# Attention with a quantised feed-forward: x and the weight units are turned by transposing DMAs of fp16 row halves

**Trace summary.** One profiled execution on the slowest core, in us unless ns is written; L12 is line 12 of the kernel. 1 busy time (PEld: TensorE's weight loads), 2 busy tenths in 40 slices (PEclk: granted clock), 3 DMA queues, 4 the chain that ended last, 5 costly groups with the idle time before them and its releaser, 6 DMA issues.

```text
span 1114.9 us, 21810 instructions
## 1 busy us (share of the span) xinstructions
PE 1058.9 (95%) x7643; PEld 627.5 (56%) x7643; DVE 912.5 (82%) x1631; ACT 486.0 (44%) x836; POOL 452.7 (41%) x594
## 2 busy tenths in 40 slices
PE   3799999999999977999999999999999999999997
PEld 3677777777787743444444444444444444444443
DVE  6888888888888858788788788888878878888864
ACT  5466666565666644334334333333433433343211
POOL 4466676666767633232223223323222322332211
PEclk9999999999999998999999999999999999999999
DMA  6111111111111002222322322322232232232230
GB/s 206 40 58 38 56 38 56 38 58 38 56 38 56 11 1 42 49 55 50 69 61 45 71 64 45 69 64 46 55 65 59 45 71 64 45 71 64 46 60 31
DMA packets 141201, 60.96 MB, mean 55 GB/s; under 512 B 125275, under 2 KB 127579, under 8 KB 141173
## 3 DMA queue, kind: packets, MB, share of 16 engines
q1 hardware_dynamic: 140453, 60.50, 22.1%
q10 hardware_dynamic: 720, 0.09, 0.1%
HBM read 21.71 MB, written 8.39 MB: 27 GB/s over the span
## 4 chain that ended last, share of the span: by engine, by line
PE 59%; DVE 2%; ACT 1%; POOL 1%; issue 1%; DMA 0%; POOLq 0%; SPq 0%; DVEq 0%; ACTq 0%
PE down_ps L1430 20%; PE up_ps L1396 19%; PE gate_ps L1396 19%; DMA hTl<-h_l 0%; DVE h_neg L1297 0%; ACT squares L1158 0%; ACT z L1164 0%; DVE z_x L1253 0%; POOL h_q L1126 0%; DVE h_x L1285 0%; DVE h_x L1291 0%; ACT h_abs L1187 0%; POOL f_rstd L1113 0%; ACT h_h L1193 0%; ACT row L1154 0%
## 5 line engine op out<-in xcount | busy, mean ns | idle before, releaser
L1126 POOL TENSOR_TENSOR h_q<-h_neg,h_nscale 128x768 f32<-128x768 f32 x64 | 103.1, 1612 | 341.4 <-DVE h_neg L1297 341.4
L1396 PE MATMUL gate_ps<-Fh,zTh 128*128 128x512 f16 (+1 forms) x384 | 139.3, 363 | 3.5 <-ACT silu L1181 2.3
L1396 PE MATMUL up_ps<-Fh,zTh 128*128 128x512 f16 (+1 forms) x384 | 139.4, 363 | 2.2 <-DVE h L1274 2.2
L1430 PE MATMUL down_ps<-Fh,hTh 128*128 128x512 f16 x352 | 134.9, 383 | 4.9 <-DMA hTl<-h_l 4.1
L1396 PE MATMUL up_ps<-Fl,zTh 128*128 128x512 f16 (+1 forms) x384 | 139.4, 363 | 0.0
L1396 PE MATMUL up_ps<-Fh,zTl 128*128 128x512 f16 (+1 forms) x384 | 139.4, 363 | 0.0
L1396 PE MATMUL gate_ps<-Fh,zTl 128*128 128x512 f16 (+1 forms) x384 | 139.3, 363 | 0.0
L1396 PE MATMUL gate_ps<-Fl,zTh 128*128 128x512 f16 (+1 forms) x384 | 139.3, 363 | 0.0
L1274 DVE SCALAR_TENSOR_TENSOR h<-up_ps,silu 128x512 f32<-128x512 f32 (+1 forms) x96 | 62.1, 647 | 92.1 <-PE up_ps L1396 91.2
L1430 PE MATMUL down_ps<-Fl,hTh 128*128 128x512 f16 x352 | 134.8, 383 | 0.0
L1430 PE MATMUL down_ps<-Fh,hTl 128*128 128x512 f16 x352 | 134.5, 382 | 0.0
(11 more groups left out here) (194 smaller groups left out, 2691.9 us busy)
## 6 DMA issues: line engine op xcount, KB each, us to landing
w_raw<-in_units SPq DMA_DIRECT2D x33, 256.0 KB, 2.8
X<-in_x SPq DMA_DIRECT2D x32, 256.0 KB, 2.7
out_x<-X SPq DMA_DIRECT2D x32, 256.0 KB, 2.3
X<-in_Wk SPq DMA_DIRECT2D x2, 512.0 KB, 8.1
X<-in_Wq SPq DMA_DIRECT2D x2, 512.0 KB, 9.9
X<-in_Wv SPq DMA_DIRECT2D x1, 1024.0 KB, 10.7
X<-in_Wo SPq DMA_DIRECT2D x1, 1024.0 KB, 11.0
zTh<-z_h SPq DMA_TRANSPOSE x31, 2.4
```

The lines of the kernel that those rows point to most:

```text
L1126: nc.gpsimd.tensor_tensor(blocks(h_q[:, halves[i]]), blocks(h_neg[:, halves[i]]), block_scalars(h_nscale[:, half_blocks[i]], half_blocks[i ...
L1396: last = nc.tensor.matmul(dst[:, 0:width(c)].rearrange("p (u n) -> p u n", n=P), x[:, a, at], w[:, units + first:units + first + count, k, :],
L1430: last = nc.tensor.matmul(down_ps[:], x[:, a, at], K[y][:, w], start=(i == 0 and n == 0), stop=(i == NT - 1 and n == 2))
```

**Old kernel.**

- time, median of 3: 1119.19 us (1118.18 to 1120.01)
- profiled execution: 1116.66 us, its span 1114.9 us
- busy over the span: PE 1058.9 us (95%), DVE 912.5 (82%), ACT 486.0 (44%), POOL 452.7 (41%)
- busy in 250 to 300 us (attention): PE 48.98 of 50.00 us, DVE 44.09, ACT 30.49, POOL 34.95; granted TensorE clock 1.00
- x_low (L617), 100 to 340 us: 22 runs, 692 ns each, 3.0 us idle before them in all
- weight_low (L647), same stretch: 22 runs, 681 ns each, no idle before them
- exp of half 0 (L437) of the next tile: starts at 311.73 us
- transposing DMA of 128x512 fp16 (zTl<-z_l, feed-forward): holds SyncE's queue 1.27 us (median of 31), lands 2.5 us after issue

**Reference program.**

```python
x = x + tanh(g_xattn[0]) * attention(layernorm(x), ctx, mask, Wq, Wk, Wv, Wo)   # 16 heads of 32, 77 keys
x = x + tanh(g_ffn[0]) * ffn(layernorm(x), w_gate, w_up, w_down)                # inner size 1408
# ffn: silu(x @ gate.T) * (x @ up.T) @ down.T; x, hidden and weights are quantised and dequantised
# in blocks of 16 to FP4 values first
```

**Change tried.** TensorE no longer transposes `xn` (from tile 2 on) and `w_q` (units 0 to 31). ScalarE and VectorE cut the high and the low half in row layout, from `xn` and `w_q` in SBUF, into one pair of buffers for x and one pair for the weight (`x_h`, `x_l`, `w_h`, `w_l`, which lie in the still unused `zTh` and `zTl`). SyncE then issues one transposing DMA for each half, to `xTh`, `xTl`, `Fh` and `Fl`: in step t those of x of tile t+2, then those of unit t. A new split into a row buffer waits for the transposes of the one before it, the query projection waits for those of its x, and two waits on TensorE's list move. SyncE's loop is written out over the tiles. `z_transpose` and the last unit stay on TensorE.

```diff
@@ -129,10 +129,11 @@
 
 def slot(parity, job):
 
-    return (5 * parity + job) % 2
-
-
-W_JOB, Q_JOB, OT_JOB, X_JOB, WO_JOB = range(5)
+    return (3 * parity + job) % 2
+
+
+Q_JOB, OT_JOB, WO_JOB = range(3)
+TURNED = 2 * 16
 
 
 def attention(nc, A, K, sem):
@@ -158,6 +159,7 @@
             ("stats", 6), ("moments", 2), ("var_eps", 1), ("neg_mean", 1), ("rstd", 1), ("shift", 1)))
         xn = sb("xn", [P, 2, D])
         xTh, xTl = sb("xTh", [P, KC * P], F16), sb("xTl", [P, KC * P], F16)
+        (x_h, w_h), (x_l, w_l) = ((K[n][:, 0, :], K[n][:, 1, :]) for n in ("zTh", "zTl"))
         qTh, qTl = sb("qTh", [P, 2, GROUPS * P], F16), sb("qTl", [P, 2, GROUPS * P], F16)
 
         neg_max = sb("neg_max", [P, 2, 8])
...
@@ -283,11 +283,33 @@
                 load_x(j, a)
                 load_unit(2 * j + a, a)
 
-            with sp.Fori(1, PAIRS) as j:
-                load(j, 0)
-                load(j, 1)
-            sp.wait_ge(w_x_done, TILES)
-            load_unit(LAST_UNIT, 1)
+            def by_chunk(ap):
+                return ap.rearrange("p (c n) -> p c n", n=P)
+
+            def turn_weight(u):
+                sp.wait_ge(wT_hi, u + 1)
+                sp.dma_start_transpose(by_chunk(Fh[:, u * D:(u + 1) * D]), w_h).then_inc(w_turned, 16)
+                sp.wait_ge(wT_lo, u + 1)
+                sp.dma_start_transpose(by_chunk(Fl[:, u * D:(u + 1) * D]), w_l).then_inc(w_turned, 16)
+
+            def turn_x(t):
+                sp.wait_ge(q_ps, t)
+                sp.wait_ge(xT_hi, t + 1)
+                sp.dma_start_transpose(by_chunk(xTh[:]), x_h).then_inc(x_turned, 16)
+                sp.wait_ge(xT_lo, t + 1)
+                sp.dma_start_transpose(by_chunk(xTl[:]), x_l).then_inc(x_turned, 16)
+
+            load(1, 0)
+            for t in range(TILES):
+                if t + 3 < TILES:
+                    load((t + 3) // 2, (t + 3) % 2)
+                elif t + 3 == TILES:
+                    sp.wait_ge(w_x_done, TILES)
+                    load_unit(LAST_UNIT, 1)
+                if t + 2 < TILES:
+                    turn_x(t + 2)
+                turn_weight(t)
+            sp.wait_ge(w_turned, TURNED * TILES)
 
         @block.gpsimd
         def _(pool):
...
@@ -325,7 +347,7 @@
                 nc.gpsimd.tensor_tensor(w_x[:], w_x[:], w_abs[:], ALU.subtract).then_inc(w_round_done, 1)
                 pool.wait_ge(w_round_done, u + 1)
                 pool.wait_ge(w_out_done, u + 1)
-                wait_past(pool, wT_ps, u)
+                wait_past(pool, wT_lo, u)
                 nc.gpsimd.tensor_tensor(blocks(w_q[:]), blocks(w_x[:]), block_scalars(w_out[:, a, :], WBLK), ALU.mult).then_inc(w_q_done, 1)
 
             def residual(t):
...
@@ -399,7 +421,7 @@
 
             def ln_apply(t, a):
                 act.wait_ge(shift_done, t + 1)
-                wait_past(act, xT_ps, t - 1)
+                wait_past(act, xT_lo, t - 1)
                 if is_tile(t, TILES):
                     act.wait_ge(w_x_done, Z_JOB - 1)
                 nc.scalar.activation(w_raw[:, Z_JOB % 2, :] if is_tile(t, TILES) else xn[:, a, :], tile(t), ACT.Identity,
@@ -409,6 +431,12 @@
                 act.wait_ge(xT_ps, t + 1)
                 nc.scalar.activation(xTh[:], ring[r][:], ACT.Copy, scale=X_SCALE).then_inc(xT_hi, 1)
 
+            def x_row_high(t, a):
+                act.wait_ge(xn_done, t + 1)
+                if not is_tile(t, 2):
+                    act.wait_ge(x_turned, TURNED * (t - 2))
+                nc.scalar.activation(x_h, xn[:, a, :], ACT.Copy, scale=X_SCALE).then_inc(xT_hi, 1)
+
             def q_high(t, a, r):
                 act.wait_ge(q_ps, t + 1)
                 nc.scalar.activation(qTh[:, a, :], ring[r][:], ACT.Copy, scale=Q_FACTOR).then_inc(q_hi, 1)
...
@@ -418,9 +446,15 @@
                 wait_past(act, w_round_done, u)
                 nc.scalar.activation(w_abs[:], w_x[:], ACT.Abs, scale=STEP).then_inc(w_abs_done, 1)
 
-            def weight_high(u, r):
-                act.wait_ge(wT_ps, u + 1)
-                nc.scalar.activation(job_dst(u, Fh, K["zTh"]), ring[r][:], ACT.Copy).then_inc(wT_hi, 1)
+            def weight_high(u):
+                act.wait_ge(w_q_done, u + 1)
+                if not is_tile(u, 0):
+                    act.wait_ge(w_turned, TURNED * u)
+                nc.scalar.activation(w_h, w_q[:], ACT.Copy).then_inc(wT_hi, 1)
+
+            def z_high():
+                act.wait_ge(wT_ps, 1)
+                nc.scalar.activation(K["zTh"][:, 0, :], ring[2][:], ACT.Copy).then_inc(wT_hi, 1)
 
             def o_high(t, r):
                 act.wait_ge(oT_ps, t + 1)
...
@@ -464,7 +498,7 @@
             def step(t, a, j):
                 first = is_tile(t, 0)
                 if not first:
-                    weight_high(t, slot(a, W_JOB))
+                    weight_high(t)
                     exp(t, 0)
                     weight_abs(t + 1)
                     if not isinstance(t, int) or t + 2 <= TILES:
@@ -482,7 +516,7 @@
                     values_high(2)
                     values_high(3)
                 if ahead(t, 2):
-                    x_high(t + 2, slot(a, X_JOB))
+                    x_row_high(t + 2, a)
                 p_high(t, 0)
                 exp(t, 1)
                 if first:
@@ -491,11 +525,11 @@
                     gate(t - 1, slot(a, WO_JOB))
                 p_high(t, 1)
                 if first:
-                    weight_high(0, slot(a, W_JOB))
+                    weight_high(0)
 
             def last_step(t, a):
 
-                weight_high(t, slot(a, W_JOB))
+                weight_high(t)
                 exp(t, 0)
                 weight_abs(t + 1)
                 p_high(t, 0)
...
@@ -617,6 +651,13 @@
                 nc.vector.scalar_tensor_tensor(out=xTl[:], in0=ring[r][:], scalar=X_SCALE, in1=xTh[:],
                                                op0=ALU.mult, op1=ALU.subtract).then_inc(xT_lo, 1)
 
+            def x_row_low(t, a):
+                dve.wait_ge(xT_hi, t + 1)
+                if not is_tile(t, 2):
+                    dve.wait_ge(x_turned, TURNED * (t - 2))
+                nc.vector.scalar_tensor_tensor(out=x_l, in0=xn[:, a, :], scalar=X_SCALE, in1=x_h,
+                                               op0=ALU.mult, op1=ALU.subtract).then_inc(xT_lo, 1)
+
             def q_low(t, a, r):
                 dve.wait_ge(q_hi, t + 1)
                 nc.vector.scalar_tensor_tensor(out=qTl[:, a, :], in0=ring[r][:], scalar=Q_FACTOR, in1=qTh[:, a, :],
@@ -642,10 +683,15 @@
                 nc.vector.tensor_scalar(w_out[:, a, :], w_scale[:], X_SCALE if is_tile(u, Z_JOB) else W_SCALE, None,
                                         ALU.mult).then_inc(w_out_done, 1)
 
-            def weight_low(u, r):
+            def weight_low(u):
                 dve.wait_ge(wT_hi, u + 1)
-                nc.vector.tensor_tensor(job_dst(u, Fl, K["zTl"]), ring[r][:], job_dst(u, Fh, K["zTh"]),
-                                        ALU.subtract).then_inc(wT_lo, 1)
+                if not is_tile(u, 0):
+                    dve.wait_ge(w_turned, TURNED * u)
+                nc.vector.tensor_tensor(w_l, w_q[:], w_h, ALU.subtract).then_inc(wT_lo, 1)
+
+            def z_low():
+                dve.wait_ge(wT_hi, TILES + 1)
+                nc.vector.tensor_tensor(K["zTl"][:, 0, :], ring[2][:], K["zTh"][:, 0, :], ALU.subtract).then_inc(wT_lo, 1)
 
             def half_scores(h):
                 return (score_ps[:, :, 0:GK].rearrange("p g (n k) -> p g n k", k=KEYS),
...
@@ -730,7 +776,7 @@
                 softmax_max(t, 0)
                 softmax_shift(t, 0)
                 if not first:
-                    weight_low(t, slot(a, W_JOB))
+                    weight_low(t)
                     sum_inverse(t - 1)
                     normalise(t - 1)
                 q_low(t + 1, 1 - a, slot(a, Q_JOB))
@@ -747,12 +793,12 @@
                     values_low(3)
                 softmax_max(t, 1)
                 if ahead(t, 2):
-                    x_low(t + 2, slot(a, X_JOB))
+                    x_row_low(t + 2, a)
                 softmax_shift(t, 1)
                 p_low(t, 0)
                 if first:
                     split_low("o")
-                    weight_low(0, slot(a, W_JOB))
+                    weight_low(0)
 
             def last_step(t, a):
                 weight_amax(t + 1, 1 - a, PAIRS)
...
@@ -895,9 +941,9 @@
                     last = nc.tensor.matmul(heads, PTl[:, h, at], vh, start=False, stop=(k == BLKS - 1), skip_group_check=True)
                 last.then_inc(pv, 1)
 
-            def weight_transpose(u, r):
-                pe.wait_ge(w_q_done, u + 1)
-                transposes(w_q, ring[r]).then_inc(wT_ps, 1)
+            def z_transpose():
+                pe.wait_ge(w_q_done, Z_JOB + 1)
+                transposes(w_q, ring[2]).then_inc(wT_ps, 1)
 
             def o_transpose(t, r):
                 pe.wait_ge(normed, t + 1)
@@ -917,15 +963,10 @@
 
                 first = is_tile(t, 0)
```

(30 more changed lines are left out.)

**Effect.** The edit cost 0.81% of the run time.

| | before | after |
|---|---|---|
| time, median | 1118.68 us (1118.02 to 1120.01, 4 runs) | 1127.57 us (1125.04 to 1130.68, 4 runs) |
| ratio to before, 95% interval | | 1.0081 [1.0060, 1.0101] |
| profiled execution, its span | 1116.66 us, 1114.9 us | 1127.56 us, 1125.8 us |
| PE busy over the span | 1058.9 us (95%) | 1049.3 us (93%) |
| one tile, median from q_low to q_low | 11.08 us | 11.09 us |

The change made the kernel slower by 0.8%. First the stretch of 250 to 300 us, which the table of before shows too, and one of the same length ahead of it. The columns are the engines' busy time with their instructions, the granted clock, the busy share of the DMA engines and what they moved.

A forecast was written before the change was run, and what follows sets the result against it. The prediction took a ring of VectorE and ScalarE, not TensorE, as the bound: -0.14 + 0.4 + 0.05 = about +0.3 us a tile, times 30, +9 us, giving 1128 us, range 1112 to 1148.

The forecast's parts named there:

- the ring: Attention tile: VectorE and ScalarE steps, shift of half 0 through x_low and statistics back to the shift, set the 11.09 us.
- The strongest way to the other side: Attention tiles: TensorE sets the tile, 0.84 us comes off 31 tiles, 26 us, giving 1093 us; chance of faster 0.26.
- The 0.42 us for four transposes: TensorE, attention tile: claimed length of each group of four transposes; the change takes two groups off.
- The step that failed: x_low in attention: reading both operands from SBUF beside GpSimd's passes was claimed to cost 0.4 us a tile.
- +0.3 us a tile: Attention tile: sum of -0.14, +0.4 and +0.05 us; times 30, +9 us.
- The feed-forward instruction from which the 0.4 us were counted: h_neg, 640 wide, feed-forward part: 2.00 us while GpSimd ran h_q, 0.82 us for the same form just ahead.
- that wait at 0.14 us: x_low's wait for its transpose in attention: 3.0 us over 22 tiles, 0.14 us each, given back by the change.
- That the transposes just fit under the ring: SyncE's queue from x_low to exp: 6.4 us against today's 6.5, just hidden, with 0.05 us a tile added.

**Why the prediction's time came true and its reason did not.**

**The main cause, which the prediction did not have: one wait on SyncE's list.** Most of the 8.9 us by which the kernel became slower is a single stall near the end of the attention part. The last q_low of that part (VectorE's low half of the queries, once in a tile) started 10.2 us later than before (390.88 instead of 380.67 us), and 8.4 of these lie in one tile. In step 29 of 32 SyncE waits for GpSimd to divide weight unit 31, in order to load the last unit, and the change put four transposing DMAs behind that wait. They went out 7.4 us late (380.19 instead of 372.81 us for the first, against the kernel with the load moved), ScalarE waited 9.27 us instead of about 2.0, and one tile took 19.44 us where it had taken 11.07. With nothing but that wait and its load moved behind the transposes of the step the kernel took 1121.37 us, 1.0015 times the kernel before with an interval of 1.0001 to 1.0029, where the change had 1.0081. That gives back 6.2 of the 8.9 us in the medians, and 7.4 us in the spans of the profiled executions. The excess of two more tiles with late transposes, some 1.3 us, is gone from the trace with the weight turned ahead of x, which took 1.0006 times as long as before (0.9990 to 1.0022). The diff showed this line; the prediction read SyncE's list for its order within one tile, and not at its ends, where the list differs.

About 1.2 of the 8.4 us reached the tile through TensorE. It stood idle from 378.06 us until the x of the last tile landed, at 383.96 us, and then worked at a granted clock of 0.50 until about 389.8 us, the lower of its two levels. The starts of the first 24 matmuls of the query projection spread over 2.43 us, where 24 of them took 1.28 us at a clock of 1.00 (from 311.35 us), and ScalarE's next cut waited 1.19 us for the projection. With the load moved it did not wait.

**That VectorE and ScalarE set the tile, right.** The prediction said that a ring of these two, not the busier TensorE, sets the tile's 11.09 us, so that TensorE's freed time becomes waiting. TensorE was 98% busy before (48.97 us from 150 to 200 us) and 93% after (46.38 us), and the tile went from 11.08 to 11.09 us. With neither TensorE nor a DMA turning x and the weight the tile was 11.09 us still, and the kernel 1.0001 times as long as before (0.9986 to 1.0016). With x_low left out besides (the low half of x, one VectorE instruction on that ring) the tile fell to about 10.5 us and the kernel to 1103.88 us. So the ring sets the tile at 11.09 us, and VectorE's 88% busy are no slack: its only wait of note, 0.98 us in a tile, is for ScalarE's part of the same ring. By the traces GpSimd has a part in it since the change, because x_low is held up by GpSimd's first rounding pass (below); no run tried that by itself. Not tried is a kernel without TensorE's transposes whose x_low keeps its old length. From x_low's start to the shift behind it the kernel before took 0.61 us and the kernel without transposes 0.89 (means of 27 tiles), so an estimate from these is that no more than about 0.3 us a tile was to be had.

**The strongest way to the other side, 1093 us because TensorE sets the tile:** ruled out by the kernel in which nothing turns x and the weight (1119.68 us). The time that it took off TensorE was also read from the wrong engine. The 0.42 us for four transposes is the length of their weight loads (PEld); their matmuls took 0.65 us in TensorE's records of the same tile, overlapping others, and TensorE's busy time fell by 0.57 us a tile, not by 0.84.

**The step that failed: x_low costs 0.4 us for its two operands in SBUF, hence +0.3 us a tile and +9 us over 30 tiles.** The mechanism is there, the size was not, and a tile grew by 0.01 us. x_low took 834 ns in the median, up to 1006, where it had taken 692 from PSUM, and GpSimd's second rounding pass, which starts while x_low runs, took 1.60 us instead of 1.27. The Trainium skill says the same (SBUF — State Buffer, "Who interferes with whom"): a VectorE instruction with two SBUF inputs and a GpSimd instruction that reads SBUF contend, and the order in which they start decides which one is blocked. The trace agrees: x_low, which starts 0.28 us before the end of the first pass, took 0.14 us more, and the second pass, which starts 0.47 us before the end of x_low, took 0.33 us more. In both the surplus is the overlap less 0.14 us. (GpSimd's spans in a profile are rough, but all tiles from 72 to 365 us give this to 0.02 us.) So the price hangs on the start. The feed-forward instruction from which the 0.4 us were counted, 2.00 us long instead of 0.82, starts 1.33 us before the end of GpSimd's instruction, and the same subtraction gives 1.19 us for it. x_low at its old place, 305.23 us, lay only 0.09 us ahead of the pass's end (305.32 us; about 0.24 us in every other tile), so by this it would have paid 0.1 us at most there; it pays more because it starts earlier now.

It starts earlier because it no longer waits for its own transpose. The prediction put that wait at 0.14 us; from the maximum to x_low it was 0.93 us before and 0.71 after, so 0.22 us came back. From x_low to the shift the step grew from 0.61 to 0.81 us in the changed kernel, and to 0.89 where no transpose was waited for (means of 27 tiles). From the maximum to the shift that makes 1.54 us before, 1.52 with the change and 1.60 with the weight turned first: the two nearly cancel.

**That the transposes just fit under the ring: nearly right.** The prediction counted 6.4 us from x_low's start until exp may run, against 6.5 on VectorE's way. In the changed kernel, from x_low at 306.90 us, ScalarE's cut of the unit ended at 313.65 us, 6.75 us later, and VectorE's shift at 313.50 us, 6.60 us later. So the transposes were the later by 0.15 us instead of the earlier by 0.1, and the earlier start of x_low paid for it. Turning the weight ahead of x took ScalarE's 2.0 us wait per tile away and left the tile at 11.10 us. In the order of the change that path has no reserve: one transpose that the queue held for 2.39 us instead of 1.27 made ScalarE wait 3.1 us, and one tile 12.01 us long. With the weight turned first one was held for 2.95 us, and the tile around it was 11.10 us.

So 1128 us against 1127.57 us measured is a coincidence: about 9 us were forecast for 30 tiles, at 0.3 us each, and about 8.4 us came in one tile.

**What to carry to other kernels.**

When work moves to a queue, read the queue's whole list, its first and last steps above all, and ask of each wait what now stands behind it: a wait that was harmless as the last entry can hold back everything put after it. A difference of two medians doesn't tell a cost in every tile from one stall; the intervals between the starts of one instruction do. An engine at 98% is not necessarily the limit if another engine's list of 88% has its waits inside a ring: take work off the busier one only after asking which instruction's end the next tile starts from. And where two engines hold each other up, price it by the overlap of the two in this place, not by the slowdown seen in another: 0.09 us of overlap and 1.33 us are not the same cost, and an instruction that comes free of a wait moves into another overlap.

**What the runs showed of the hardware.**

A transposing DMA of 128x512 fp16 from SBUF to SBUF mostly held SyncE's queue 1.19 to 1.28 us and landed 2.4 to 2.5 us after its issue, in the attention part with four of them in a tile as in the feed-forward part. Now and then one was held longer: 2.39 us in the changed kernel at 265.03 us, 2.18 us at the same step with only the last load moved, and 2.95 us at another step (235.58 us) with the weight turned ahead of x. The cause of that was not looked into.

A VectorE instruction with two operands in SBUF and a GpSimd instruction with operands in SBUF held each other up: the one that started second took longer, by the time that they overlapped less about 0.14 us (x_low 0.10 to 0.33 us more for overlaps of 0.24 to 0.47 us; GpSimd's second pass 0.33 us more for 0.47 us). What the 0.14 us are, no run shows.

In the stall TensorE stood idle from 378.06 to 383.96 us. The granted clock in the records stayed at 1.00 for nearly all of that time, fell to 0.50 about 1 us before work came, stayed there for the first 5.8 us of the work and then rose to 1.00 (the stretch, its us, the busy time of PE, PEld, DVE, ACT and POOL with their instructions, the granted clock, the DMA engines' busy share and GB/s):

```profile
378.00:383.00 5.00, 0.06 (x1) 0.00 (x0) 1.83 (x3) 0.00 (x0) 1.59 (x3) 0.99 0.38 90
383.00:389.00 6.00, 5.04 (x51) 5.04 (x52) 1.52 (x3) 2.40 (x4) 0.56 (x1) 0.50 0.37 75
390.00:396.00 6.00, 5.67 (x49) 3.90 (x47) 4.12 (x6) 3.40 (x6) 4.00 (x4) 1.00 0.08 17
```

It isn't the mark of this stall alone. Where nothing turned x and the weight, and no such stall occurred, TensorE stood idle for 2.19 us up to 389.88 us and the clock was 0.50 from 390 to 393 us.
